# Layer normalisations of two batches moved into the preceding layer, at two places of an eight-layer kernel

## The chip, the cores and the metric

The kernel runs on one core of a Trainium2 chip. A core has TensorE (PE, matrix products; its weight loads are the row PEld), VectorE (DVE), ScalarE (ACT), GpSimd (POOL) and SyncE (SP, which issues DMAs), each with its own instruction queue; they meet at semaphores. The metric is the device time of one execution in microseconds (us); a comparison is made on medians of several executions.

## The reference, cut to what matters

A stream `x` of 4 batches, 512 tokens and 128 features passes through eight layers, each added to the stream after a layer normalisation of its input:

```python
x = x + _L2_attn_ref(_layernorm(x), ...)   # a decaying weighted average over tokens (RWKV)
x = x + _L2_ffn_ref(_layernorm(x), ...)    # expert-choice attention: 8 experts take 64 tokens each
x = x + _L3_attn_ref(_layernorm(x), ...)   # a state-space scan, with a norm and a residual of its own
x = x + _L3_ffn_ref(_layernorm(x), ...)    # 64 experts, 8 per token, capacity 32
...
def _layernorm(x, axis=-1, eps=1e-05):
    m = jnp.mean(x, axis=axis, keepdims=True)
    v = jnp.var(x, axis=axis, keepdims=True)
    return (x - m) / jnp.sqrt(v + eps)
```

Four layers come before these; the change touches none of them.

## The kernel before

The stream lies in SBUF as `core.X`, 128 tokens on the partitions, 16 tiles of 128x128; a batch is four tiles (`TB` = 4, `B` = 4). Each layer is a block with one program per engine. Between two layers all engines meet, GpSimd clears the semaphores of the finished layer one by one (`retire`, L142 is its meeting point), and they meet again. So nothing of a layer runs before the layer ahead of it has ended on all engines.

**LayerNorm.** `statistics` issues on VectorE four `bn_stats` (L68), a memset, four `bn_aggr` (L73) and one add of epsilon (L75). `root` is one GpSimd power -0.5 of 128x4 values (L97). `finish` waits for it, does one Newton step in four 128x4 operations, each of which waits for the last (L81, L83, L85, L87), and then writes four normalised tiles (L91). `vector` is `statistics` and then `finish`, so it stands still during the root.

**Layer 2 attention** (`layer2_attn`). VectorE's order is written by hand: for each batch `differences` (L342 to L352), `normalise(b+1)`, `quotient(b-1)` (L378, a reciprocal L381, L386), `sums(b)` (L364 to L372), `ln.statistics(b+2)`, `add(b-2)` (L171, the stream's addition). After the loop come `quotient(3)`, `add(2)`, `add(3)`. GpSimd does `last_difference(b)` (L228) and `output(b)`, four operations of 128x512 (L235, L239, L241, L244), which begin when L369 of `sums(b)` is done; `quotient(b)` needs the third of them. TensorE writes the output of batch b to PSUM (`write`, L307) when the quotient of b is there and the addition of b-1 has been made.

**Layer 2 ffn** (`layer2_ffn`). The first of its two blocks routes: VectorE normalises the four batches in a row into `xg`; for each batch TensorE turns four tiles (L2746), ScalarE copies them (L2728), TensorE multiplies them with the router (L2749) and ScalarE takes the exponential (L2733). When all four exponentials are there, VectorE goes on with the choice of 64 tokens per expert (L2766 onwards), all experts and batches at once.

**Layer 3 attention** (`layer3_attn`). VectorE, per batch: `second_root(b)` (L596 to L624, ending in the normalised `z`), `first_root(b+1)`, `scan(b-1)` (L636, L642), `keep(b)` (L630, which rewrites the stream), `add(b-1)`. TensorE, per batch: turn `z` (L548), two products (L556), then `write(b-1)` (L565).

**Layer 3 ffn** (`layer3_ffn`). The routing block: VectorE normalises batch 0, then for each batch normalises b+1 and works on the logits of b (L3250 onwards), which come over TensorE's turn (L3205), ScalarE's copy (L3189) and the router product (L3211):

```python
normalise(0)
for b in range(B):
    if b + 1 < B:
        normalise(b + 1)
    c = Chain(dve, vec, b * VEC)
    dve.wait_ge(logits_done, b + 1)
```

In both ffn layers GpSimd's roots stand among memsets, copies, an iota and a cast. A second block of each does the experts' work.

## Time and profile before

| | |
|---|---|
| Time, median of 3 executions | 1787.26 us (1782.83 to 1789.83) |
| Profiled execution | 1785.2 us, its span 1783.4 us |
| Busy share of the span | PE 80%, DVE 58%, ACT 45%, POOL 21% |
| Mean granted TensorE clock | 0.890 |
| Layer 2 attention (1349.5 to 1432) | 82.5 us, DVE busy 71.75 |
| Layer 2 ffn, routing (1435 to 1477) | 42 us, DVE busy 31.69, PE 12.54 |
| Layer 3 attention (1582 to 1626) | 44 us, DVE busy 30.79, PE 26.76 |
| Layer 3 ffn, routing (1628 to 1688) | 60 us, DVE busy 40.44, PE 20.40 |

The last four lines are stretches of the profiled execution, counted from its first instruction. TensorE's high share belongs mostly to the first 1340 us and to the two expert blocks; in the four stretches listed it is not the busiest engine.

### The profile page before, as it was taken

Reading aid. Unit: us, or ns where it says so; the run is one execution under the profiler, and the core shown is the slowest. Engines: PE = TensorE matmul, PEld = TensorE weight load, DVE = VectorE, ACT = ScalarE, POOL = GpSimd, SP = SyncE. Lnnn points to the kernel's source line nnn. Section 1 sums busy time; section 2 is a strip of 40 time slices with the busy share of each in tenths; the row PEclk is TensorE's granted clock in tenths of the full one; section 3 lists DMA queues with packets and bytes.
Section 4 is the critical chain, followed back from the end, with each engine's and each line's share of the span. In section 5 each row is a group of like instructions: output and inputs, shape, how many; then the busy total and the mean of one; then the engine's idle time right before and its main releaser. Section 6 shows DMA issues by size and latency. Waiting matters only on the chain. (4 is left out here: it accounts for less than half of the span.)

```text
span 1783.4 us, 29575 instructions
## 1 busy us (share of the span) xinstructions
PE 1418.9 (80%) x10353; PEld 995.6 (56%) x10353; DVE 1033.3 (58%) x3024; ACT 810.2 (45%) x1783; POOL 367.9 (21%) x554
## 2 busy tenths in 40 slices
PE   3868896898899888978999999987964437955397
PEld 1445553465666566656667666756961216833287
DVE  5646653788776677533555555653226964446543
ACT  1646663566656565525655655544641113311111
POOL 1212221543232324110000000042053410011130
PEclk7989997899999999989999999998996658965599
DMA  4322212000000000013000000023653000020110
GB/s 134 130 80 76 76 41 83 22 22 22 22 22 21 2 23 22 2 42 122 1 1 1 1 1 1 1 72 108 172 147 150 0 1 0 1 71 9 34 30 25
DMA packets 59854, 79.94 MB, mean 45 GB/s; under 512 B 8084, under 2 KB 48702, under 8 KB 57790
## 3 DMA queue, kind: packets, MB, share of 16 engines
q1 hardware_dynamic: 56570, 71.98, 13.7%
q0 software_dynamic: 2816, 5.77, 1.1%
q8 instruction: 86, 1.41, 0.4%
q14 instruction: 58, 0.48, 0.1%
q10 hardware_dynamic: 324, 0.30, 0.1%
HBM read 53.53 MB, written 17.04 MB: 40 GB/s over the span
## 5 line engine op out<-in xcount | busy, mean ns | idle before, releaser
L1622 DVE TENSOR_REDUCE L0a_neg_max<-L0a_psA 128x1 f32<-128x512 f32 (+3 forms) x256 | 109.2, 485 | 77.7 <-PE L0a_psA L1448 73.5
L1416 ACT ACTIVATE arena<-L0a_psB 128x512 f32<-128x512 f32 (+1 forms) x192 | 90.7, 524 | 61.4 <-PE L0a_psB L1473 61.2
L2476 PE MATMUL L0f_psR<-arena,L0f_hT 128*128 128x512 f32 x192 | 104.4, 646 | 13.8 <-ACT L0f_hT L2350 11.1
L2290 POOL TENSOR_TENSOR L0f_qk<-L0f_qk,L0f_part 128x512 f32<-128x512 f32 x64 | 81.0, 1266 | 148.8 <-DVE L0f_part L2558 148.8
L1832 ACT ACTIVATE L1a_probs<-L1a_psS,L1a_neg_max 128x512 f32<-128x512 f32 (+3 forms) x128 | 67.2, 528 | 70.8 <-DVE L1a_neg_max L2061 70.8
L1445 PE MATMUL L0a_psA<-L0a_k_stack,L0a_q_stack 96*128 96x512 bf16 (+3 forms) x256 | 68.5, 319 | 35.8 <-DMA L0a_k_stack<-L0a_k_rows 25.7
L2547 DVE TENSOR_REDUCE L0f_norms<-L0f_squares 128x8 f32<-128x512 f32 x64 | 43.7, 683 | 73.8 <-ACT L0f_squares L2355 73.7
L1927 PE MATMUL L1a_psS<-L1a_xT,L1a_proj 128*128 128x512 f32 (+3 forms) x256 | 85.0, 454 | 0.0
L1469 PE MATMUL L0a_psB<-L0a_q_stack,L0a_k_stack 99*128 99x512 bf16 (+3 forms) x256 | 66.3, 311 | 18.0 <-ACT L0a_q_stack L1408 18.0
L2297 POOL TENSOR_TENSOR L0f_qk<-L0f_qk,L0f_inv_norm 128x512 f32<-128x512 f32 x64 | 65.3, 1042 | 69.6 <-DVE L0f_inv_norm L2580 69.6
L1817 ACT ACTIVATE L1a_proj<-L1a_psJ 128x512 f32<-128x512 f32 x128 | 77.1, 602 | 3.4 <-PE L1a_psJ L1900 2.1
L1952 PE MATMUL L1a_psO<-L1a_probsT,L1a_proj 128*128 128x512 f32 (+3 forms) x256 | 77.5, 447 | 0.9 <-ACT L1a_probsT L1839 0.9
L1900 PE MATMUL L1a_psJ<-L1a_xT,L1a_folded 128*128 128x512 f32 x128 | 70.4, 632 | 9.2 <-ACT L1a_proj L1817 8.5
L2017 DVE SCALAR_TENSOR_TENSOR L1a_look<-L1a_th_look,const_f 128x512 f32<-128x512 f32 x32 | 22.2, 692 | 89.8 <-ACT L1a_th_look L1823 89.8
L2417 PE MATMUL L0f_psS<-arena 64*64 64x128 f32 (+1 forms) x1024 | 71.6, 273 | 0.0
L2417 PEld LDWEIGHTS L0f_psS<-arena 64*64 64x64 f32 x1024 | 56.0, 136 | 23.0 <-issue 23.0
L780 ACT ACTIVATE L1f_hT<-L1f_psH,arena 128x128 f32<-128x128 f32 x184 | 52.6, 368 | 31.6 <-PE L1f_psH L815 31.0
L1445 PEld LDWEIGHTS L0a_psA<-L0a_k_stack,L0a_q_stack 96*128 96x128 bf16 x256 | 25.9, 101 | 72.2 <-DVE L0a_neg_max L1622 21.4
L3356 PE MATMUL L3f_psC<-L3f_y,L3f_onehot 128*128 128x128 f32 x512 | 64.2, 281 | 0.8 <-DVE L3f_y L3422 0.8
L1952 PEld LDWEIGHTS L1a_psO<-L1a_probsT,L1a_proj 128*128 128x128 f32 x256 | 47.5, 196 | 28.8 <-issue 17.3
L3356 PEld LDWEIGHTS L3f_psC<-L3f_y,L3f_onehot 128*128 128x128 f32 x512 | 61.4, 197 | 3.2 <-issue 1.4
L2061 DVE TENSOR_REDUCE L1a_neg_max<-L1a_psS 128x1 f32<-128x512 f32 (+3 forms) x128 | 59.9, 488 | 3.3
(540 smaller groups left out, 3731.9 us busy)
## 6 DMA issues: line engine op xcount, KB each, us to landing
arena<-in_L1f_up SPq DMA_DIRECT2D x46, 258.0 KB, 2.5
arena<-in_L3f_gate_up SPq DMA_DIRECT2D x4, 1536.0 KB, 12.3
L0a_q_rows<-L0a_parts SPq DMA_DIRECT2D x36, 128.0 KB, 2.4
L0a_q_stack<-L0a_q_rows SPq DMA_DIRECT2D x48, 96.0 KB
L0a_k_stack<-L0a_k_rows SPq DMA_DIRECT2D x45, 96.0 KB
L0f_v_over<-L0f_v SPq DMA_DIRECT2D x8, 520.0 KB, 5.7
L0f_v_over<-L0f_v SPq DMA_DIRECT2D x8, 390.0 KB, 3.8
arena<-in_L1a_qkv SPq DMA_DIRECT2D x1, 3072.0 KB, 10.4
```

The costliest lines, as they stand in the source:

```text
L1416: act.activation(probs[:, n % PSLOTS, unit_at[u]:unit_at[u] + unit_width_t(u)], psB[:, u, 0:unit_width_t(u)], ACT.Exp).then_inc(probs_read ...
L1445: pe.matmul(psA[:, m % 2, at:at + (i + 1) * P], q_stack[0:ROWS, n % KEEP, i * P:(i + 1) * P], k_stack[0:ROWS, n % KEEP, 0:(i + 1) * P], st ...
L1622: last = dve.tensor_reduce(neg_max[:, n % 2, i:i + 1], psA[:, m % 2, at:at + (i + 1) * P], AX, ALU.max, negate=True)
L1817: act.activation(proj[:, h % RING, kind, :], psJ[:, kind % 2, :], ACT.Copy, scale=SCALE if kind == AC else 1.0).then_inc(proj_ready, 1)
L1832: last = act.activation(probs[:, u, at:at + (i + 1) * P], psS[:, u, at:at + (i + 1) * P], ACT.Exp, bias=neg_max[:, i:i + 1], accum_out=sum ...
L1900: last = pe.matmul(ps, weights, tokens_of(b * H + h), start=True, stop=True)
L1927: pe.matmul(psS[:, u, at:at + (i + 1) * P], proj[:, h % RING, AC, i * P:(i + 1) * P], tokens_of(b * H + h)[:, 0:(i + 1) * P], start=True, ...
L1952: last = pe.matmul(psO[:, k * P:S], proj[:, h % RING, VO, k * P:(k + 1) * P], probsT[:, k, k * P:S], start=h == 0 and k == 0, stop=h == H ...
L2290: pool.tensor_tensor(at, at, part[:, n % 2, :], ALU.add).then_inc(added_swapped, 1)
L2417: last = pe.matmul(psS[half * WIN:(half + 1) * WIN, odd, c * P + k0:(c + 1) * P], qT[r, i, c, q_at:q_at + WIN], kT[r, i, c, k_at:k_at + P ...
L2476: last = pe.matmul(ps, hT[:, t * P:(t + 1) * P], w["wqkv"][:, l, "qkv".index(kind), :], start=True, stop=True)
L3356: last = pe.matmul(psC[:, t // 4, (t % 4) * P:(t % 4 + 1) * P], onehot[:, j % 2, t * P:(t + 1) * P], y[:, j, :], start=j == 0 and t % 4 == ...
```

## The change

An object `Carried` holds the normalised copy `xg`, the LayerNorm buffers and three semaphores of a later layer, and lives while the layer ahead of it runs. Its semaphores are not in the list that `retire` clears. `AHEAD` = 2 batches are normalised early. In `layer2_attn` the statistics of batch 0 follow `differences(3)`, their end follows `sums(3)`, the statistics of batch 1 follow `add(1)` and their end follows `add(2)`; GpSimd takes the roots after `last_difference(3)` and after `output(3)`. In `layer3_attn` the statistics of batch 0 follow `add(1)`, their end and the statistics of batch 1 follow `keep(3)`, and the end of batch 1 follows `scan(3)`. The ffn layers begin their own normalising with batch 2; `layer2_ffn` also has the memset of `xg` ahead of the root now.

```diff
@@ class LayerNorm
-    def __init__(self, nc, ctx, name, core):
+    def __init__(self, nc, ctx, name, core, semaphore=None):
+        semaphore = semaphore or core.semaphore
...
+class Carried:
+    AHEAD = 2
+    def __init__(self, nc, ctx, core, name, tiles, row):
+        self.xg = ctx.enter_context(nc.sbuf_tensor(name + "_xg", [P, tiles, row], F32))
+        self.ln = LayerNorm(nc, ctx, name + "_ln", core, core.lasting)
...
+    def statistics(self, dve, b):
+        self.ln.statistics(dve, b, self.x(b))
+    def finish(self, dve, b):
+        self.ln.finish(dve, b, self.x(b), self.normal(b))
+    def root(self, pool, b):
+        self.ln.root(pool, b)
...
@@ layer2_attn, GpSimd
                 for b in range(B):
                     last_difference(b)
+                    if b == B - 1:
+                        core.sparse.root(pool, 0)
                     output(b)
                     if b + 2 < B:
                         ln.root(pool, b + 2)
+                core.sparse.root(pool, 1)
@@ layer2_attn, VectorE
                     differences(b)
+                    if b == B - 1:
+                        dve.wait_ge(added, 1)
+                        core.sparse.statistics(dve, 0)
...
                     sums(b)
                     if b + 2 < B:
                         ln.statistics(dve, b + 2, tokens(b + 2))
+                    if b == B - 1:
+                        core.sparse.finish(dve, 0)
                     if b >= 2:
                         add(b - 2)
+                dve.wait_ge(added, 2)
+                dve.wait_ge(core.sparse.ln.ready, TB)
+                core.sparse.statistics(dve, 1)
                 quotient(B - 1)
                 add(B - 2)
+                core.sparse.finish(dve, 1)
                 add(B - 1)
@@ layer3_attn, GpSimd, at the end
+                for b in range(core.last.AHEAD):
+                    core.last.root(pool, b)
@@ layer3_attn, VectorE
                     keep(b)
+                    if b == B - 1:
+                        core.last.finish(dve, 0)
+                        dve.wait_ge(core.last.ln.ready, TB)
+                        dve.wait_ge(added, 2)
+                        core.last.statistics(dve, 1)
                     if b >= 1:
                         add(b - 1)
+                    if b == B - 2:
+                        dve.wait_ge(added, 1)
+                        core.last.statistics(dve, 0)
                 scan(B - 1)
+                core.last.finish(dve, 1)
                 add(B - 1)
@@ layer2_ffn
-                    ln.root(pool, 0)
                     pool.memset(xg[:, NT:NT + TB, :], 0.0)
+                    ln.root(pool, AHEAD)
...
-                    for b in range(1, B):
+                    for b in range(AHEAD + 1, B):
                         ln.root(pool, b)
...
-                    for b in range(B):
+                    for b in range(AHEAD, B):
                         ln.vector(dve, b, lambda t: core.X[:, b * TB + t, :], lambda t: xg[:, b * TB + t, 0:D])
@@ layer3_ffn
-                    ln.root(pool, 0)
...
-                    ln.root(pool, 1)
...
-                    for b in range(2, B):
+                    for b in range(AHEAD, B):
                         ln.root(pool, b)
...
-                    normalise(0)
                     for b in range(B):
-                        if b + 1 < B:
+                        if AHEAD <= b + 1 < B:
                             normalise(b + 1)
```

## Rows read from the trace of the kernel before

**Rows 1.** Stretch: length; busy PE, PEld, DVE, ACT, POOL; PEclk, DMA share, GB/s.

```profile
1435.00:1477.00 42.00, 12.54 (x24) 3.31 (x25) 31.69 (x103) 4.74 (x8) 6.41 (x11) 0.50 0.00 1
```

**Rows 2.** Timeline, VectorE, layer 2 attention: start, us, operation, [idle before <- releaser].

```profile
1379.97 0.68 DVE L378 SCALAR_TENSOR_TENSOR L2a_out_den<-L2a_gate,L2a_out_den 128x512 f32<-128x512 f32 x1
...
1410.37 1.66 DVE L378 SCALAR_TENSOR_TENSOR L2a_out_den<-L2a_gate,L2a_out_den 128x512 f32<-128x512 f32 x1
...
1419.48 0.68 DVE L171 TENSOR_TENSOR X<-X,L2a_psY 128x512 f32<-128x512 f32 x1
1422.64 1.73 DVE L378 SCALAR_TENSOR_TENSOR L2a_out_den<-L2a_gate,L2a_out_den 128x512 f32<-128x512 f32 x1 [2.48 <-POOL L2a_out_den L241]
...
1431.32 0.69 DVE L171 TENSOR_TENSOR X<-X,L2a_psY 128x512 f32<-128x512 f32 x1 [2.23 <-PE L2a_psY L307]
```

**Rows 3.** Timeline, GpSimd, end of layer 2 attention.

```profile
1410.21 1.27 POOL L228 TENSOR_TENSOR L2a_diff<-L2a_top,L2a_peak 128x512 f32<-128x512 f32 x1
1419.13 1.09 POOL L235 TENSOR_TENSOR L2a_part<-L2a_diff,L2a_num 128x512 f32<-128x512 f32 x1 [7.65 <-DVE L2a_num L369]
...
1422.57 1.26 POOL L244 TENSOR_TENSOR L2a_out_num<-L2a_out_num,L2a_part 128x512 f32<-128x512 f32 x1
```

**Rows 4.** Timeline, all engines: two operations that lasted longer than their like.

```profile
1372.23 0.85 DVE L75 TENSOR_SCALAR L2a_ln_spread<-L2a_ln_meanvar 128x4 f32<-128x4 f32 x1
...
1408.41 1.72 POOL L244 TENSOR_TENSOR L2a_out_num<-L2a_out_num,L2a_part 128x512 f32<-128x512 f32 x1
```

**Rows 5.** Timeline, VectorE, routing of layer 2 ffn.

```profile
1435.34 0.48 DVE L2761 MEMSET L2f_score<- 128x512 f32 x1 [3.33 <-PEq L142]
...
1443.57 0.16 DVE L81 TENSOR_TENSOR L2f_ln_corr<-L2f_ln_guess 128x4 f32<-128x4 f32 x1 [1.14 <-POOL L2f_ln_guess L97]
...
1445.39 0.87 DVE L68 BATCH_NORM_STATS2 L2f_ln_stats<-X 128x6 f32<-128x128 f32 x4
...
1458.09 0.43 DVE L2766 TENSOR_SCALAR L2f_score<-L2f_score 128x512 f32<-128x512 f32 x1 [3.75 <-ACT L2f_score L2733]
```

**Rows 6.** Timeline, TensorE, the two routing stretches and layer 3 attention.

```profile
1453.63 1.24 PE L2746 MATMUL L2f_psT<-const_f,L2f_xg 128*128 128x128 f32 x4 [0.63 <-DVE L2f_xg L91]
1455.56 1.87 PE L2749 MATMUL L2f_psL<-L2f_xT,w_L2f_router 128*8 128x512 f32 x2 [0.69 <-ACT L2f_xT L2728]
...
1613.63 1.16 PE L548 MATMUL L3a_psT<-const_f,L3a_z 128*128 128x128 f32 x4 [2.19 <-DVE L3a_z L624]
...
1634.00 1.15 PE L3205 MATMUL L3f_psT<-const_f,L3f_xg 128*128 128x128 f32 x4 [8.46 <-DVE L3f_xg L91]
1635.90 1.97 PE L3211 MATMUL L3f_psL<-w_L3g_router,L3f_xT 128*128 128x64 f32 x8 [0.75 <-ACT L3f_xT L3189]
```

**Rows 7.** Timeline, VectorE, layer 3 attention.

```profile
1588.46 0.86 DVE L585 BATCH_NORM_STATS2 L3a_stats<-X 128x6 f32<-128x128 f32 x4
...
1589.85 0.16 DVE L596 TENSOR_TENSOR L3a_corr<-L3a_guess 128x4 f32<-128x4 f32 x1
...
1621.10 0.69 DVE L171 TENSOR_TENSOR X<-X,L3a_psY 128x512 f32<-128x512 f32 x1 [4.22 <-PE L3a_psY L565]
...
1625.58 0.69 DVE L171 TENSOR_TENSOR X<-X,L3a_psY 128x512 f32<-128x512 f32 x1 [2.16 <-PE L3a_psY L565]
```

**Rows 8.** Timeline, GpSimd, two roots in layer 3 attention.

```profile
1588.63 1.98 POOL L481 TENSOR_TENSOR L3a_guess<-L3a_spread,const_f 128x4 f32<-128x4 f32 x2 [1.67 <-DVE L3a_spread L615]
```

**Rows 9.** Timeline, VectorE, routing of layer 3 ffn.

```profile
1628.67 0.87 DVE L68 BATCH_NORM_STATS2 L3f_ln_stats<-X 128x6 f32<-128x128 f32 x4 [2.41 <-PEq L142]
...
1640.65 0.41 DVE L3250 TENSOR_REDUCE L3f_neg_max<-L3f_psL 128x4 f32<-128x256 f32 x1
```

**Rows 10.** TensorE alone: stretch, length, busy (count), clock, DMA share, GB/s.

```profile
1385.00:1387.00 2.00, 2.00 (x5) 0.75 0.02 4
...
1696.00:1700.00 4.00, 4.00 (x28) 0.50 0.20 59
...
1720.00:1724.00 4.00, 4.00 (x45) 1.00 0.00 0
```

More of the change, by code:

```diff
@@ L55, in __init__ @@
         self.rstd = ctx.enter_context(sb(name + "_rstd", [P, TB], F32))
-        self.step = core.semaphore(ctx, name + "_step")
-        self.rooted = core.semaphore(ctx, name + "_rooted")
-        self.ready = core.semaphore(ctx, name + "_ready")
+        self.step = semaphore(ctx, name + "_step")
+        self.rooted = semaphore(ctx, name + "_rooted")
+        self.ready = semaphore(ctx, name + "_ready")
     def vector(self, dve, n, src, dst):
@@ L97, in root, with x, normal @@
         pool.tensor_tensor(self.guess[:, :], self.spread[:, :], self.minus_half, ALU.pow).then_inc(self.rooted, 1)
+class Carried:
[3 more added lines that the diff above has]
+        self.ln = LayerNorm(nc, ctx, name + "_ln", core, core.lasting)
+        self.core = core
+    def x(self, b):
+        return lambda t: self.core.X[:, b * TB + t, :]
+    def normal(self, b):
+        return lambda t: self.xg[:, b * TB + t, 0:D]
+    def statistics(self, dve, b):
[4 more added lines that the diff above has]
+        self.ln.root(pool, b)
 class Core:
@@ L138, in semaphore, with lasting @@
         return sem
+    def lasting(self, ctx, name):
+        return self.ctx.enter_context(self.nc.semaphore(name))
     def retire(self):
@@ L2688, in sem @@
             return core.semaphore(ctx, "L2f_" + name)
-        ln = LayerNorm(nc, ctx, "L2f_ln", core)
+        ln, xg = core.sparse.ln, core.sparse.xg
+        AHEAD = core.sparse.AHEAD
         w = core.w["L2f"]
-        xg = sb("xg", [P, NT + TB, G])
         xT = sb("xT", [P, S])
@@ L3109, in sem @@
             return core.semaphore(ctx, "L3f_" + name)
-        ln = LayerNorm(nc, ctx, "L3f_ln", core)
+        ln, xg = core.last.ln, core.last.xg
+        AHEAD = core.last.AHEAD
         w = core.w["L3f"]
         rows = nc.dram_tensor("L3f_rows", (T + 1, ROW), F32, kind="Internal").ap()
-        xg = sb("xg", [P, NT, ROW])
         empty = sb("empty", [1, ROW])
@@ L3553, in program @@
                 core.retire()
-        for layer in (layer2_attn, layer2_ffn, layer3_attn):
-            layer(nc, core)
-            core.retire()
+        with ExitStack() as second:
+            core.sparse = Carried(nc, second, core, "L2f", NT + TB, D + 64)
+            for layer in (layer2_attn, layer2_ffn):
+                layer(nc, core)
+                core.retire()
+        core.last = Carried(nc, ctx, core, "L3f", NT, D + 64)
+        layer3_attn(nc, core)
+        core.retire()
         layer3_ffn(nc, core)
```

## The prediction

> **What bounds the kernel now.** I read the page first: TensorE is busy for 80% of the span, which would make changes on VectorE look worthless. The busy table by stage corrects that. In the routing stretch of layer 2 ffn VectorE is busy for 31.69 of 42 us and TensorE for 12.54, at a clock of 0.50 [rows 1]. The share of the whole span says nothing here; each of the four stretches that the change touches has to be read by its own timeline. There I looked for two things: what stands at the head of a stretch before the engines' chain can begin, and where in the layer ahead VectorE stands idle.
>
> The heads are pure waits for normalised data. In layer 2 ffn VectorE starts at 1435.34 and takes up the choice of tokens at 1458.09, 22.75 us later [rows 5]. A normalisation fills most of that: TensorE waits for `xg` before each turn, 0.63 us before the last [rows 6]. In layer 3 ffn VectorE starts at 1628.67, TensorE's first turn at 1634.00 after waiting for `xg`, and the first work on logits at 1640.65, 11.98 us from the start [rows 6, 9].
>
> In the layers ahead there is idle time at the very end: 2.48 us before the last L378 and 2.23 us before the last addition in layer 2 attention [rows 2], 4.22 and 2.16 us before the last two additions in layer 3 attention [rows 7]. Elsewhere layer 2 attention leaves VectorE little idle time (71.75 of 82.5 us busy), so what is put there is paid in full unless it takes the place of a stall.
>
> **The units.** `statistics` and what follows it: from 1588.46 to 1589.85, 1.39 us [rows 7]. `finish` without a stall: from 1443.57 to 1445.39, 1.82 us [rows 5]; four tile writes of it are about 1.0, the four small operations 0.8. The root costs VectorE 1.14 us of idle time where it is waited for at once [rows 5]; moved, it lies between the two halves and costs nothing, for the work between them covers it.
>
> **Layer 2 attention: +3.6 us.** First insertion, `statistics(0)` at 1410.37, +1.39. But the L378 that now stands there took 1.66 us where its like took 0.68, since GpSimd's L228 ran until 1411.48 [rows 2, 3]. Behind the statistics, of which only the last operation is of a kind that was held [rows 4], and that one comes after 1411.48, L378 begins at 1411.76, after L228, and is 0.98 shorter. Net +0.41. The root that GpSimd now takes ahead of `output(3)` lies in its idle 7.65 us [rows 3].
>
> Second insertion, `finish(0)`, at 1419.48 + 0.41 = 1419.89. By idle time alone it would fit: additional work of 1.82 + 1.39 up to the last L378, against 2.48 of idle and the 1.05 by which that L378 is stretched. But it falls on GpSimd's four 128x512 operations, which run without a pause from 1419.13 to 1423.83 [rows 3], now 1419.54 to 1424.24. A 128x4 operation, L75, took 0.85 us where the L81 of its size took 0.16 [rows 4, 5], and an L244 took 1.72 where another took 1.26 [rows 3, 4]: the two engines hold each other up, an operation at a time, and take turns. `finish(0)` has four operations that each wait for the last, so between two of them GpSimd can start its next one. Four dependent operations against four long ones: the last small one is through at about 1424.27. Then tile writes 1.02, `add(1)` 0.61, `statistics(1)` 1.39, L378 0.68: its end is at 1427.97 instead of 1424.37. That is +3.6. Without any hold-up it would be +0.4 (L378 would still wait for L244). If GpSimd's second root too stood in the way, 1.0 more: +4.6. I take +3.6, since just these kinds of operations were held [rows 4].
>
> What is queued behind on VectorE: `add(1)` comes 5.8 us later, and TensorE's `write(2)` waits for it, but `add(2)`, which needs that, comes only after the late quotient. The third piece, `finish(1)`, stands between `add(2)` and `add(3)`, in the 2.23 idle us [rows 2]; GpSimd is done by then, 1.82 fits, 0 us. Without that cover it would cost 1.82.
>
> The Trainium skill (page "SBUF — State Buffer", section "Who interferes with whom") speaks against this place: a VectorE instruction with two SBUF inputs contends with a GpSimd instruction that reads SBUF, and the loser waits for the whole instruction. L81, L83 and L87 are of that kind. By the rule the layer costs +3.6, by idle time alone +0.4; the trace agrees at L244, which gave way to VectorE.
>
> **Layer 2 ffn, routing: -6.85 us.** TensorE can turn batch 0 at once. A batch costs it 1455.56 - 1453.63 = 1.93 us from turn to router product and 1.87 for that, 3.80 in a row; from the last turn to VectorE's L2766 it was 1458.09 - 1453.63 = 4.46 [rows 5, 6]. 3 x 3.80 + 4.46 + 0.05 = 15.9 instead of 22.75. TensorE sets the pace only if batches 2 and 3 come in time: VectorE had its second batch done 1445.39 - 1435.34 = 10.05 us after the start [rows 5], and the second it now does, batch 3, is wanted at 3 x 3.80 = 11.4. 1.35 us to spare; GpSimd's memset and copies stand ahead of the roots in nearly the old order.
>
> **Layer 3 attention: +1.4 us.** `statistics(0)` comes after `add(1)` and ahead of `second_root(3)`, on whose `z` TensorE waits 2.19 us [rows 6]: on the path, +1.39. `finish(0)` and `statistics(1)`, 1.82 + 1.39 = 3.21, stand in the 4.22 idle us before `add(2)`, and `finish(1)`, 1.82, in the 2.16 before `add(3)` [rows 7]: 0 us. These idle times are waits for TensorE, which shifts as a whole. If the cover of `finish(1)` were gone, +1.8. GpSimd's roots have only 128x4 values: two of them ran from 1588.63 for 1.98 us while L596 at 1589.85 took its plain 0.16 [rows 7, 8], so roots hold nothing up.
>
> **Layer 3 ffn, routing: -8.05 us.** The turn starts at once; 1635.90 - 1634.00 = 1.90 to the product, 1.97 for it, 0.05 to L3250 [rows 6]: 3.92 instead of 11.98. Batch 1 is ready too, and from there the loop has its old order. The iota and the cast on GpSimd now come at once and are over, after under 4 us, when VectorE starts.
>
> **The clearing of semaphores: -0.2.** 30 semaphores stood between layer 2 attention and ffn, where VectorE was idle for 3.33 us, and 23 between layer 3's halves, 2.41 us [rows 5, 9]: at most 0.13 each. Layer 2 ffn clears three fewer: 0 to 0.4.
>
> Sum: 3.6 - 6.85 + 1.4 - 8.05 - 0.2 = -10.1 us. The profiled execution of 1785.2 (span 1783.4 and 1.8 around it) becomes 1775.1; it lay 2.1 below the median, so the median is put at 1787.26 - 10.1 = 1777.2.
>
> **Rivals.**
> - *No hold-up in layer 2 attention.* VectorE slips its small operations between GpSimd's. For it: they touch four values per partition. Against: [rows 4]. -13.3, 1774.0. Chance 0.10.
> - *TensorE's clock rises in the denser routing.* It is busy for 3.11 of 3.80 us there. A clock of 0.75 over 1385 to 1387 is a rise in the middle of a gapless run [rows 10]; the whole routing stretch had 0.50 [rows 1], with pauses as now. At the high level each batch saves up to 1.55 us, until batch 3's end at 10.05 sets the pace; the last product then ends the chain near 12.7. 3.2 us more gain: 1774.0. Chance 0.09.
> - *Roots hold VectorE up after all*, once at L378 and once at L596 of batch 3, 1.0 each: 1779.2. Against: [rows 7, 8]. Chance 0.06.
> - *The gain is not there*: TensorE isn't ready at the head, or the two covers of `finish(1)` fail, or both. Around 1783, chance 0.04.
> - *The other side: slower.* The expert blocks start after other pauses and their clock rises later. At 0.50 TensorE does 28 matmuls in 4 us, at 1.00 45 [rows 10]: a microsecond at the low level loses 0.38. To end 0.5% (8.9 us) above the old time, 19.0 us must be lost: 50 us more at the low level, more than half of one expert block. From that point it decides; 1796. Against: the pause ahead of each block is unchanged. Chance 0.03.
>
> **How the numbers follow.** The forecast has 0.68, with a range of its own of 1774.8 to 1779.2, from the 0.4 and 1.0 either way in the terms and about 1.5 in the median. Change and no change can be told apart from about 0.5%, 8.9 us, so below 1778.3 it is faster. The forecast is only 1.1 us beyond that: three quarters of its chance is faster, 0.51, and 0.17 within. With the first two rivals, 0.70 faster; with the third and fourth, 0.27 the same; 0.03 slower. The range leaves out the tails of the last two: 1772.8 to 1780.5.
>
> **What would show it.** In the new trace: L378 of batch 2 without its stretch; in `finish(0)` of layer 2 attention L81 to L87 at 0.5 to 1.3 us each instead of 0.16, and L378 of batch 3 ending 3.6 us later; L2766 about 15.9 us after the start of its stretch with clock 0.50; L596 of batch 3 in layer 3 attention after 1.4 us of statistics and the idle time before the last two additions nearly filled; L3250 3.9 us after the start. Wrong would be: no stretched small operations (more gain), a turn in layer 2 ffn that waits for `xg` (less), or TensorE not starting within a few tenths.

## The result and the profile after

| | before | changed |
|---|---|---|
| median of six runs, us | 1787.18 (1782.83 to 1789.99) | 1772.49 (1763.73 to 1777.94) |
| ratio | | 0.9918 [0.9891, 0.9945] |
| profiled execution, us | 1785.2 | 1773.98 |
| its span, us | 1783.4 | 1771.8 |

The changed kernel is faster by 0.8%. The forecast of 1777.2 lies inside the interval of the ratio (0.9945 x 1787.2 = 1777.4), but the median lies 0.3 us below the lower end of the range, 1772.8. So the range missed, on the side of more gain.

The first thing to read is the span cut at the same marks in both traces. The marks are the first copy of the turned batch in layer 2 attention, the first write of `score` and its reciprocal in layer 2 ffn, the first statistics and the last scan of layer 3 attention, and the first maximum of logits (L3250 of before, L3300 after) in layer 3 ffn. "Rest" runs from there to the end. The table is worked out from the timelines of each trace; all times are us.

```
                to L2    L2 attn   L2 ffn    L2 ffn choice  L3 attn  to first  rest
                attn               routing   and experts             maximum
before          1356.7   78.7      23.2      125.8          37.8     18.4      142.8
changed         1357.7   82.2      15.7      124.2          38.6     10.4      143.1
```

The two stretches that were to shrink did, by 7.55 and 8.04 us; the two that pay grew, by 3.48 and 0.79; together -11.3. "Choice and experts" shrank by 1.7, of which 0.2 is the clearing of semaphores; the remainder is taken up under the runs of the kernel before. Outside its span the changed kernel takes 2.2 us where the kernel before takes 1.8, which the last part comes back to. Line numbers have moved: L75 of before is now L76, L81 to L87 are L82 to L88, the tile writes L92, L171 is L201, L378 is L411, L2766 is L2819.

**Layer 2 attention.** The timeline of VectorE in the changed kernel, in the last batch (start, duration, then the instruction, then idle time before it and what ended it). This trace is 1.0 us later here than that of before.

```profile
1412.72 0.17 DVE L76 TENSOR_SCALAR L2f_ln_spread<-L2f_ln_meanvar 128x4 f32<-128x4 f32 x1
1412.81 0.69 DVE L411 SCALAR_TENSOR_TENSOR L2a_out_den<-L2a_gate,L2a_out_den 128x512 f32<-128x512 f32 x1
...
1420.95 0.76 DVE L82 TENSOR_TENSOR L2f_ln_corr<-L2f_ln_guess 128x4 f32<-128x4 f32 x1
1421.74 1.01 DVE L84 TENSOR_TENSOR L2f_ln_corr<-L2f_ln_corr,L2f_ln_spread 128x4 f32<-128x4 f32 x1
1422.79 0.17 DVE L86 TENSOR_SCALAR L2f_ln_corr<-L2f_ln_corr 128x4 f32<-128x4 f32 x1
1422.99 1.10 DVE L88 TENSOR_TENSOR L2f_ln_rstd<-L2f_ln_corr,L2f_ln_guess 128x4 f32<-128x4 f32 x1
1424.13 2.02 DVE L92 TENSOR_SCALAR L2f_xg<-X,L2f_ln_meanvar,L2f_ln_rstd 128x128 f32<-128x128 f32 x4
...
1428.19 0.69 DVE L411 SCALAR_TENSOR_TENSOR L2a_out_den<-L2a_gate,L2a_out_den 128x512 f32<-128x512 f32 x1
...
1434.31 1.12 DVE L92 TENSOR_SCALAR L2f_xg<-X,L2f_ln_meanvar,L2f_ln_rstd 128x128 f32<-128x128 f32 x4
1435.82 0.69 DVE L201 TENSOR_TENSOR X<-X,L2a_psY 128x512 f32<-128x512 f32 x1 [0.40 <-PE L2a_psY L340]
```

And the timeline of GpSimd over the same time:

```profile
1420.60 1.09 POOL L265 TENSOR_TENSOR L2a_part<-L2a_diff,L2a_num 128x512 f32<-128x512 f32 x1 [6.23 <-DVE L2a_num L402]
1421.65 1.09 POOL L269 TENSOR_TENSOR L2a_out_den<-L2a_diff,L2a_den 128x512 f32<-128x512 f32 x1
1422.82 1.26 POOL L271 TENSOR_TENSOR L2a_out_den<-L2a_out_den,L2a_diff 128x512 f32<-128x512 f32 x1
1424.04 1.26 POOL L274 TENSOR_TENSOR L2a_out_num<-L2a_out_num,L2a_part 128x512 f32<-128x512 f32 x1
```

Read the ends against each other. L82 ends at 1421.71, L265 of GpSimd at 1421.69. L84 ends at 1422.75, L269 at 1422.74. L88 ends at 1424.09, L271 at 1424.08. Each small operation that was held ends as a GpSimd operation ends; L86 slipped into the gap between L269 and L271 at its plain 0.17. Then the first tile write was held by L274, which makes the group 2.02 long where the one at 1434.31 takes 1.12. L411 of batch 3 ends at 1428.88; less the offset of 1.03 that is 1427.85, and 1424.37 before [rows 2]: +3.5. The stretch of L378 in batch 2 [rows 2] is gone, 0.69 now. `finish(1)` is covered: 0.40 us of idle time is left before the last addition. (The first row says that the L76 of `statistics(0)` was not held.)

**Layer 2 ffn, routing.** TensorE, VectorE, and the busy table of the stretch (start:end, length, busy time and instructions of PE, PEld, DVE, ACT and POOL, then the granted clock) in the changed kernel:

```profile
1439.86 1.09 PE L2799 MATMUL L2f_psT<-const_f,L2f_xg 128*128 128x128 f32 x4 [4.08 <-PEq L172]
1441.70 1.88 PE L2802 MATMUL L2f_psL<-L2f_xT,w_L2f_router 128*8 128x512 f32 x2 [0.75 <-ACT L2f_xT L2781]
1443.50 1.12 PE L2799 MATMUL L2f_psT<-const_f,L2f_xg 128*128 128x128 f32 x4
1445.31 1.87 PE L2802 MATMUL L2f_psL<-L2f_xT,w_L2f_router 128*8 128x512 f32 x2 [0.69 <-ACT L2f_xT L2781]
...
1450.72 1.12 PE L2799 MATMUL L2f_psT<-const_f,L2f_xg 128*128 128x128 f32 x4
```

```profile
1439.85 0.48 DVE L2814 MEMSET L2f_score<- 128x512 f32 x1 [3.34 <-PEq L172]
...
1455.05 0.43 DVE L2819 TENSOR_SCALAR L2f_score<-L2f_score 128x512 f32<-128x512 f32 x1 [5.31 <-ACT L2f_score L2786]
```

```profile
1439.85:1455.05 15.20, 11.72 (x24) 3.24 (x24) 7.20 (x37) 4.74 (x8) 4.26 (x9) 0.50 0.01 2
```

No turn waits for `xg` any more; only ScalarE's copy stands between turn and product. The cycle is 1443.50 - 1439.86 = 3.64 the first time and 3.61 after, where the forecast had 3.80. VectorE takes up the choice 15.20 us after the start instead of 22.75 [rows 5].

**Layer 3.** The timeline of VectorE from the last batch of layer 3 attention to the first maximum in layer 3 ffn, and the one of TensorE:

```profile
1617.19 0.69 DVE L201 TENSOR_TENSOR X<-X,L3a_psY 128x512 f32<-128x512 f32 x1 [0.23 <-PE L3a_psY L609]
...
1621.53 0.69 DVE L201 TENSOR_TENSOR X<-X,L3a_psY 128x512 f32<-128x512 f32 x1 [0.22 <-PE L3a_psY L609]
1628.70 0.42 DVE L3300 TENSOR_REDUCE L3f_neg_max<-L3f_psL 128x4 f32<-128x256 f32 x1 [6.49 <-PE L3f_psL L3262]
```

```profile
1610.35 1.15 PE L592 MATMUL L3a_psT<-const_f,L3a_z 128*128 128x128 f32 x4 [3.62 <-DVE L3a_z L668]
...
1624.78 1.09 PE L3256 MATMUL L3f_psT<-const_f,L3f_xg 128*128 128x128 f32 x4 [3.29 <-PEq L172]
1626.62 1.97 PE L3262 MATMUL L3f_psL<-w_L3g_router,L3f_xT 128*128 128x64 f32 x8 [0.75 <-ACT L3f_xT L3240]
```

TensorE waits 3.62 us for `z` where it waited 2.19 [rows 6]: the statistics of 1.39 us are on the path, as forecast. Everything else of the two normalisations is covered: 0.23 and 0.22 us of idle time are left before the last two additions, where 4.22 and 2.16 stood [rows 7]. In layer 3 ffn the first maximum comes 1628.70 - 1624.78 = 3.92 us after the turn starts.

Part of what this stretch lost was hold-up by GpSimd too, which the forecast did not price. In the kernel before, VectorE's small operations of batches 0 and 1 ran beside GpSimd's iota and cast (VectorE, then GpSimd):

```profile
1631.68 1.59 DVE L85 TENSOR_SCALAR L3f_ln_corr<-L3f_ln_corr 128x4 f32<-128x4 f32 x1
...
1637.15 1.83 DVE L81 TENSOR_TENSOR L3f_ln_corr<-L3f_ln_guess 128x4 f32<-128x4 f32 x1 [1.13 <-POOL L3f_ln_guess L97]
```

```profile
1631.42 1.82 POOL L3176 IOTA L3f_onehot<- 128x2048 int32 x1
...
1637.08 1.88 POOL L3180 CAST L3f_count<-L3f_onehot 128x2048 f32<-128x2048 int32 x1
```

L85 ends at 1633.27 and L81 at 1638.98, within 0.03 us of the ends of the iota and the cast; their plain durations are 0.17 and 0.16. So 1.42 + 1.67 = 3.1 of the 8.04 us were stalls in the chain of VectorE that led to the first maximum. Whether moving the iota and the cast alone would have saved them was not tried.

### The profile page after: what moved, and what is told of

Its sections match the earlier page's. It is cut to its first block and busy times, and to the rows that moved or that the text cites. A ratio compares the mean times of both kernels' runs of the same rounds, so it can differ in the third digit from the quotient of the medians.

```text
span 1771.8 us, 29574 instructions
## 1 busy us (share of the span) xinstructions
PE 1420.1 (80%) x10353; PEld 996.8 (56%) x10353; DVE 1031.4 (58%) x3024; ACT 809.9 (46%) x1783; POOL 368.7 (21%) x554
## 5 line engine op out<-in xcount | busy, mean ns | idle before, releaser
L2529 PE MATMUL L0f_psR<-arena,L0f_hT 128*128 128x512 f32 x192 | 103.8, 640 | 13.9 <-ACT L0f_hT L2403 11.1
## 6 DMA issues: line engine op xcount, KB each, us to landing
arena<-in_L3f_gate_up SPq DMA_DIRECT2D x4, 1536.0 KB, 12.3
arena<-in_L1a_qkv SPq DMA_DIRECT2D x1, 3072.0 KB, 10.1
```

The costliest lines, as they stand in the source:

```text
L2529: last = pe.matmul(ps, hT[:, t * P:(t + 1) * P], w["wqkv"][:, l, "qkv".index(kind), :], start=True, stop=True)
```

## The experiments

Kernels that are compared with each other ran on one chip together, beside runs of the kernel before (25 of them for the changed kernel again, the two halves and the better order; 17 for the two single moves; 14 for the last two). Single executions scatter: over the 62 runs of the kernel before that kernels were compared with, the standard deviation is 4.5 us, from 1774.9 to 1794.3, with a mean of 1785.4 and a median of 1786.0. A difference of means of 12 against 25 runs is therefore known to about 3 us, and step costs of 1 to 4 us have to be read from traces, not from times.

The first three, and the two further traces of the kernel before, deal with the question that the result left: the steps, as the traces show them, come to 11.3 us, and the medians of six differ by 14.7. Either the steps are all of it and the remainder is scatter of executions, or the change gives something more elsewhere.

**The changed kernel once more**, with no edit, for the scatter.

> The changed kernel once more, unaltered. Theory A (the gain is what the moved normalisations give, and the rest is spread between executions): the ratio settles nearer to 0.993, a gain of 12 to 13 us, within the interval of 9.8 to 19.5 us that the first comparison left. Theory B (a further gain of several us belongs to the change, since TensorE's clock comes out higher in it): 14 to 15 us again, and a mean granted clock above that of the kernel before in every run.

Measured: 1774.14 (1764.09 to 1777.95, 8 runs) against 1785.88, ratio 0.9934 [0.9909, 0.9958]. The stretches came out as before, to 0.1 us: 82.2, 15.7, 124.1, 38.6, 10.4. With the six runs of the result there are 14: mean 1772.3, median 1774.0. Against the first 31 runs of the kernel before (mean 1785.4) the gain is 13.1 ± 2.9 us at 95%. The 11.3 us lie in that interval, and so do the 14.7. The other theory's sign, a granted clock above that of the kernel before in every run, did not show: 0.893 to 0.900 against 0.881 to 0.896. But its mean over the 14 runs is higher, 0.895 against 0.890. To take 11.6 us at a clock of 0.50 out of the span raises the mean by itself to about 0.892 (an estimate from these numbers), so a small further gain that goes with the clock is neither shown nor ruled out.

**The half for layer 2 ffn alone.** Taken out of the changed kernel:

```
-        core.last = Carried(nc, ctx, core, "L3f", NT, D + 64)
         layer3_attn(nc, core)
...
-                        core.last.finish(dve, 0)
-                        core.last.statistics(dve, 1)
...
-                core.last.finish(dve, 1)
```

and layer 3 ffn makes all four normalisations itself again.

> Only the half that carries layer 2 ffn's first two batches; layer 3 as before. By the two traces that lie side by side: +3.5 in layer 2 attention, -7.55 in the routing, -0.2 for the semaphores, so 4.3 us of gain from these steps, 1783. Theory B: 6 us or more, since the expert block behind it was 1.3 to 1.5 us shorter too. Rival (nothing is gained at this place, for the hold-up by GpSimd eats it): 0 to 1 us.

Measured: 1782.07 (1776.94 to 1784.76, 12 runs), ratio 0.998 [0.9958, 1.0002]; by means a gain of 3.8 ± 2.5 us. The trace has layer 2 attention at 82.2 as in the changed kernel and layer 3 untouched (37.8 and 18.4). But its routing stretch took 13.1 instead of 15.7. TensorE and the busy table in that kernel:

```profile
1443.38 1.12 PE L2788 MATMUL L2f_psT<-const_f,L2f_xg 128*128 128x128 f32 x4
1445.18 1.02 PE L2791 MATMUL L2f_psL<-L2f_xT,w_L2f_router 128*8 128x512 f32 x2 [0.69 <-ACT L2f_xT L2770]
1446.14 0.66 PE L2788 MATMUL L2f_psT<-const_f,L2f_xg 128*128 128x128 f32 x4
...
1448.89 1.10 PE L2788 MATMUL L2f_psT<-const_f,L2f_xg 128*128 128x128 f32 x4 [0.36 <-DVE L2f_xg L92]
```

```profile
1439.70:1445.00 5.30, 4.01 (x10) 1.54 (x10) 3.93 (x19) 1.65 (x3) 3.27 (x8) 0.53 0.01 3
1445.00:1448.00 3.00, 2.11 (x8) 0.61 (x8) 1.75 (x13) 1.31 (x3) 1.02 (x1) 1.00 0.00 0
```

From 1445 the clock is 1.00: the product takes 1.02 instead of 1.87, the turn 0.66 instead of 1.12, and now the turn of batch 3 waits for `xg`, as the rival of the rising clock said. That execution shows the rival's mechanism: VectorE takes up the choice 12.64 us after the start, where the rival had 12.7, and that is 2.6 us earlier than in the changed kernel. The code of this stretch is that of the changed kernel, whose two traces show 0.50 throughout, as do the three of kernels below that leave this stretch alone (`finish(0)` earlier, the statistics moved, the better order). Up to the rise TensorE did the same in both: idle for 4.08 us, then turn, product, turn in 1.09, 1.88 and 1.12. So the rise does occur in this stretch, in one of six executions, and what sets it off was not found.

**The half for layer 3 ffn alone.** Taken out of the changed kernel:

```
-                        core.sparse.statistics(dve, 0)
...
-                        core.sparse.finish(dve, 0)
...
-                core.sparse.statistics(dve, 1)
...
-                core.sparse.finish(dve, 1)
...
-                    for b in range(AHEAD, B):
+                    for b in range(B):
```

> Only the half that carries layer 3 ffn's first two batches. +1.4 in layer 3 attention, -8.05 in the routing: 6.65 us of gain, near 1780.5. In the trace the first L3250-like reduction 4 us after the routing's start. Theory B: 8 us or more.

Measured: 1776.56 (1770.81 to 1781.75, 12 runs), ratio 0.995 [0.9932, 0.9969]; by means a gain of 8.5 ± 2.9 us. Layer 2 is as before (78.7 and 23.2), layer 3 as in the changed kernel (38.7 and 10.3). The two halves together give 3.8 + 8.5 = 12.3 us (± 3.8), the whole 13.1 ± 2.9: no sign that they give more together. The steps give 11.0 to 11.5 us by the traces, and the times don't contradict it. (4.3 and 6.65 were expected of the halves; both lie within what was measured.) The larger half is the one in layer 3, which pays little in the layer that carries it.

**The kernel before, twice more**, with no edit, for the stretch of choice and experts, which was 125.8 in the first trace of before and 124.2 after.

> The kernel before, unaltered, for a second trace of it. If the spread between executions comes from stretches that the change does not touch, the four stretches that it touches keep their lengths within 1 us (22.75 us to L2766, 11.98 us to L3250), while the time up to layer 2 attention (1349.5 us) and the expert blocks differ by several us.

> As before_look1, a third trace of the kernel before: the touched stretches the same within 1 us, the time up to layer 2 attention and the expert blocks different.

Measured: 1787.15 and 1785.67 us, spans 1785.3 and 1783.9. The stretch is 124.0 in both, and 126.4 in the kernel with the layer 3 half alone, whose code is the same there; in the changed kernel and its variants it goes from 124.1 to 125.6. So the 1.7 us are scatter, but for the 0.2. Layer 3 attention, too, is 37.3 in both and 37.8 in the first trace. Against these two the changed kernel stands at +3.48, -7.56, +1.34 and -8.03, with -0.2 for the semaphores: -11.0 us.

**`finish(0)` earlier.** The theory of the hold-up says that it is GpSimd's four operations that cost, not the work. So `finish(0)` was put where GpSimd is idle, some 5 us ahead of them:

```
+                    if b == B - 1:
+                        core.sparse.finish(dve, 0)
                     sums(b)
                     if b + 2 < B:
                         ln.statistics(dve, b + 2, tokens(b + 2))
-                    if b == B - 1:
-                        core.sparse.finish(dve, 0)
```

> The changed kernel with one piece of work moved: in layer 2 attention the end of batch 0's normalisation stands ahead of sums(3), when GpSimd is idle, instead of behind it, beside GpSimd's four operations. If GpSimd holds the small operations up: each lasts 0.16 us instead of 0.8 to 1.1, the last quotient's first operation ends 2.2 us later than in the kernel before instead of 3.5, and layer 2 ffn starts 1.2 us earlier than in the changed kernel. If they are slow for another reason: they stay at 0.8 to 1.1 us, and the layer is longer, since all of it is now on the path.

Measured: 1771.88 (1767.33 to 1775.05, 6 runs) against 1786.62, ratio 0.9924 [0.9897, 0.9951]. The timelines of VectorE and of GpSimd:

```profile
1413.68 0.16 DVE L88 TENSOR_TENSOR L2f_ln_rstd<-L2f_ln_corr,L2f_ln_guess 128x4 f32<-128x4 f32 x1
1413.88 1.11 DVE L92 TENSOR_SCALAR L2f_xg<-X,L2f_ln_meanvar,L2f_ln_rstd 128x128 f32<-128x128 f32 x4
...
1420.37 1.11 DVE L76 TENSOR_SCALAR L2f_ln_spread<-L2f_ln_meanvar 128x4 f32<-128x4 f32 x1
1421.49 1.73 DVE L411 SCALAR_TENSOR_TENSOR L2a_out_den<-L2a_gate,L2a_out_den 128x512 f32<-128x512 f32 x1
```

```profile
1420.20 1.26 POOL L271 TENSOR_TENSOR L2a_out_den<-L2a_out_den,L2a_diff 128x512 f32<-128x512 f32 x1
1421.42 1.26 POOL L274 TENSOR_TENSOR L2a_out_num<-L2a_out_num,L2a_part 128x512 f32<-128x512 f32 x1
```

The same small operations take 0.15 to 0.17 here and the tile writes 1.11. Layer 2 attention is 81.0 long: +2.3, against +3.5, where +2.2 was expected. The hold-up hasn't gone, it has moved: now L76 (1.11 for 0.17) and L411 (1.73 for 0.69, as before the change) meet GpSimd. The work in it costs what idle time allows, the collisions the remainder. The difference of 1.2 us is too small for the times to show.

**The statistics of layer 3 attention ahead of the addition.** If their 1.39 us are on the path because `z` waits behind them, they cost nothing in the time in which VectorE waits for the product anyway:

```
+                    if b == B - 2:
+                        dve.wait_ge(added, 1)
+                        core.last.statistics(dve, 0)
                     if b >= 1:
                         add(b - 1)
-                    if b == B - 2:
-                        dve.wait_ge(added, 1)
-                        core.last.statistics(dve, 0)
```

> The changed kernel with one other piece moved: in layer 3 attention the statistics of batch 0 stand ahead of add(1), in idle time, instead of behind it. If they were on the path: 1.4 us less from the layer's first statistics to its last scan than in the changed kernel, and TensorE's wait for z of batch 3 back at 2.2 us. If TensorE's own chain hid them: no difference.

Measured: 1775.02 (1765.41 to 1781.33, 12 runs), ratio 0.9939 [0.9917, 0.9961]. TensorE's row in that kernel:

```profile
1609.64 1.15 PE L592 MATMUL L3a_psT<-const_f,L3a_z 128*128 128x128 f32 x4 [2.19 <-DVE L3a_z L668]
```

The wait is back at 2.19, the very value of before [rows 6], and the layer is 36.8 long instead of 38.6. Of these 1.8 us 1.4 are the wait; 0.3 come from L609, which took 1.16 instead of 1.44 at a clock of 1.00 instead of 0.79. That the statistics were on the path is shown. The time doesn't show it: 1775.0 is no better than the changed kernel's, and a saving of 1.4 us is below what 12 runs resolve.

**A better order in both layers.** This kernel ran with the first group; the two moves above take it apart. It has the statistics of layer 3 attention ahead of the addition, and in layer 2 attention `finish(0)` moved to behind the last quotient, next to `finish(1)`, so that of the moved work only statistics meet GpSimd; each of the two batches has its own small tiles for that:

```
-                    if b == B - 1:
-                        core.sparse.finish(dve, 0)
                     if b >= 2:
                         add(b - 2)
                 dve.wait_ge(added, 2)
-                dve.wait_ge(core.sparse.ln.ready, TB)
                 core.sparse.statistics(dve, 1)
-                quotient(B - 1)
                 add(B - 2)
+                quotient(B - 1)
+                core.sparse.finish(dve, 0)
                 core.sparse.finish(dve, 1)
                 add(B - 1)
```

> Both halves, with other places for the moved work. Layer 2 attention: batch 0 and 1 have LayerNorm buffers and semaphores of their own, the statistics of batch 1 follow add(1), add(2) comes ahead of the last quotient, and both ends of the normalisations come after that quotient, when GpSimd is done. Layer 3 attention: the statistics of batch 0 stand ahead of add(1), in its 2.9 idle us, instead of behind it. If the hold-up by GpSimd's four operations and the 1.4 us on the path of layer 3 attention are the two costs of the change: layer 2 attention +1.2 instead of +3.5 and layer 3 attention 0 instead of +1.4, 3.7 us faster than the changed kernel. If the small operations are not held by GpSimd but cost this much anywhere: only 1.4 faster.

Measured: 1768.75 (1766.31 to 1776.15, 6 runs), ratio 0.9922 [0.9893, 0.995]; by means a gain of 14.9 ± 3.8 us. VectorE in that kernel:

```profile
1418.60 1.11 DVE L76 TENSOR_SCALAR L2f_ln_spread<-L2f_ln_meanvar 128x4 f32<-128x4 f32 x1
...
1420.22 1.23 DVE L429 SCALAR_TENSOR_TENSOR L2a_out_den<-L2a_gate,L2a_out_den 128x512 f32<-128x512 f32 x1
```

Layer 2 attention is 79.9 long, 2.3 less than in the changed kernel and 1.2 more than before, as expected, and layer 3 attention 36.8, 1.8 less. Two collisions are left: L76 with 1.11 for 0.17 and L429 with 1.23 for 0.69. The mean is the best of all kernels, but its interval overlaps that of the changed kernel's; that this order is the better one rests on the two traces' 4.0 us, not on the times.

**One batch ahead instead of two.** The forecast says that TensorE sets the pace of the routing stretch only because batches 2 and 3 come in time. With batch 0 alone carried over, VectorE would set it:

```
-                core.sparse.root(pool, 1)
...
-                core.sparse.statistics(dve, 1)
...
-                core.sparse.finish(dve, 1)
...
+            core.sparse.AHEAD = 1
```

> The changed kernel with one batch instead of two carried into layer 2 ffn (two into layer 3 ffn as before). If TensorE's chain of four batches sets the routing's length when two are carried, and VectorE's normalisations when fewer are: VectorE's three normalisations end at 14.5 us, L2766 comes 18.3 us after the start instead of 15.2, and layer 2 attention is 1.4 us shorter than in the changed kernel (no second statistics ahead of the last quotient), so 1.7 us slower than the changed kernel. If one batch were enough to start TensorE's chain early: L2766 at 15.2 us and 1.4 us faster than the changed kernel.

Measured: 1774.89 (1765.86 to 1780.74, 10 runs) against 1785.87, ratio 0.9937 [0.9911, 0.9964]. TensorE and VectorE:

```profile
1450.18 1.25 PE L2794 MATMUL L2f_psT<-const_f,L2f_xg 128*128 128x128 f32 x4 [0.65 <-DVE L2f_xg L92]
...
1454.61 1.25 PE L2794 MATMUL L2f_psT<-const_f,L2f_xg 128*128 128x128 f32 x4 [0.63 <-DVE L2f_xg L92]
```

```profile
1459.08 0.43 DVE L2814 TENSOR_SCALAR L2f_score<-L2f_score 128x512 f32<-128x512 f32 x1 [3.75 <-ACT L2f_score L2781]
```

Every turn after the first waits for `xg` again, the cycle is 4.43, and VectorE takes up the choice 17.85 us after the start (18.3 was expected), 2.65 later than with two batches. Layer 2 attention is 1.5 shorter. So the second batch is worth 2.6 - 1.5 = 1.1 us. This kernel also shows the mis-sized term: a turn that waits for its tiles takes 1.25, since it starts when the first of the four is there. One whose tiles are all there takes 1.09 to 1.12. The time, 11 us below the kernel before, can't tell this kernel from the one with two batches.

**Turns one batch ahead of the products**, on top of the better order: with two halves of `psT` and `xT`, TensorE turns batch b + 1 while ScalarE copies batch b.

```
+                    turn_batch(0)
                     for b in range(B):
+                        if b + 1 < B:
+                            turn_batch(b + 1)
                         pe.wait_ge(xt_ready, b + 1)
```

> The reordered kernel, and in the routing of layer 2 ffn TensorE turns batch b+1 ahead of the router product of b, ScalarE copies it ahead of the exponential of b; two buffers for each. It takes the 0.7 us waits for ScalarE out of TensorE's chain. If TensorE's chain sets the length: the pace passes to VectorE's batch 3, done 9.9 us after the start, and L2766 comes at about 14.3 us instead of 15.2, up to 1 us earlier if the clock rises. If VectorE sets it already: no change at 15.2.

Measured: 1773.0 (1769.59 to 1776.81, 5 runs), ratio 0.9916 [0.9887, 0.9945]. TensorE:

```profile
1448.44 1.33 PE L2822 MATMUL L2f_psT<-const_f,L2f_xg 128*128 128x128 f32 x4 [0.65 <-DVE L2f_xg L92]
1449.70 1.88 PE L2830 MATMUL L2f_psL<-L2f_xT,w_L2f_router 128*8 128x512 f32 x2
1452.97 1.24 PE L2822 MATMUL L2f_psT<-const_f,L2f_xg 128*128 128x128 f32 x4 [1.40 <-DVE L2f_xg L92]
1454.15 2.63 PE L2830 MATMUL L2f_psL<-L2f_xT,w_L2f_router 128*8 128x512 f32 x4
```

TensorE's weight loads for the last two products, and the busy table of the whole stretch:

```profile
1454.15 0.10 PEld L2830 LDWEIGHTS L2f_psL<-L2f_xT,w_L2f_router 128*8 128x8 f32 x2 [0.22 <-issue]
1454.90 0.10 PEld L2830 LDWEIGHTS L2f_psL<-L2f_xT,w_L2f_router 128*8 128x8 f32 x2 [0.65 <-ACT L2f_xT L2798]
```

```profile
1444.03:1457.44 13.41, 10.69 (x24) 3.42 (x24) 6.96 (x38) 4.74 (x8) 4.29 (x9) 0.50 0.01 2
```

The wait for VectorE takes the place of most waits for ScalarE: 1.40 us before the turn of batch 3. VectorE takes up the choice 13.41 us after the start (14.3 was expected), 1.8 less than in the changed kernel. The four matmuls of the last two products took 2.63 us together, where two took 1.88 earlier. That is not a faster clock: it is 0.50 throughout, and each of the eight matmuls of L2830 took 1.02 to 1.06, as in the changed kernel. The product of batch 3 began at 1454.90, while that of batch 2 ran until 1456.03, and both took their 1.88 (ScalarE's exponentials follow at 1456.06 and 1456.82); the two ran side by side for 1.13 us. They write different rows of `psL`; why they can overlap was not tested. VectorE normalises a batch in 4.4 to 4.5 us, slower than TensorE's 3.61, so a faster TensorE gives little more. The time shows no gain over the better order (1768.75, on another chip), and 1.8 us would be too little for 5 runs to show.

## Why the prediction was right and where it was wrong

| step | forecast | trace | |
|---|---|---|---|
| layer 2 attention | +3.6 | +3.5 | held operations, confirmed by `finish(0)` moved |
| layer 2 ffn, routing | -6.85 | -7.55 | cycle 3.61, not 3.80 |
| layer 3 attention | +1.4 | +0.8 to +1.4 | on the path, confirmed by the statistics moved |
| layer 3 ffn, routing | -8.05 | -8.04 | 3.1 of it hold-up by GpSimd |
| semaphores | -0.2 | -0.2 | |
| sum over the span | -10.1 | -11.0 to -11.5 | |
| outside the span | 0 | +0.35 | in every run with the layer 3 half |

**The mechanisms.** Each stood where the forecast put it. In layer 2 attention L411 of batch 3 ended at 1427.85 (offset taken off), and 1427.97 was forecast. The one detail that differed is that L86 slipped through and the first tile write was held in its place. In layer 3 attention the whole 1.4 us show against the two further traces of before; against the first trace 0.6 of it was given back, since L609 took 1.44 us where its like took 2.07, at a clock of 0.79 instead of 0.50 (in the two further traces one L565 took 1.56, so there the two sides are alike). The clearing of semaphores can be read from the last addition of layer 2 ffn to the first statistics of layer 3 attention: the addition came 4.48 us earlier than before, the statistics 4.70.

**The price of a collision.** The Trainium skill (page "SBUF — State Buffer", section "Who interferes with whom") says that an instruction of VectorE with two SBUF inputs contends with a GpSimd instruction that reads SBUF, and that the one that comes second waits for the whole instruction of the other. The trace agrees for L82, L84 and L88, of two inputs, with 0.76, 1.01 and 1.10 us, and 0.15 and 0.16 for the same instructions where GpSimd was idle. The forecast drew only on that part of the section. It says too that a tensor_scalar can contend, in a mode that uses both ports. The traces agree there too: L76, which took 1.11 for 0.17 in three of the kernels, L85 of before beside the iota and the tile writes L92 with 2.02 for 1.12 are of that operation. They don't agree for GpSimd's root, which reads SBUF too: L596, of two inputs, took its plain 0.16 beside one [rows 7, 8]. By its own rows the forecast had counted L75 and L85 among those that can be held; the tile writes it left at their plain 1.02.

**The step that failed** has two parts, and the second decides; a third, small one works against them.

The first is a term of the sum. "A batch costs it 1455.56 - 1453.63 = 1.93 us from turn to router product" was read from a turn that waited for its tiles [rows 6]. It starts with the first of the four and trickles on with VectorE's tile writes. With all four there, turn and copy take 1.80 to 1.81 us, measured in the changed kernel. The remaining 0.06 or so per cycle is overlap: the product's record ends at 1441.70 + 1.88 = 1443.58, and the next turn starts at 1443.50. The cycle is 3.61 instead of 3.80, and over three cycles and the last turn that is 0.7 us. The measured sum over the span has 0.9 to 1.4 us more than the forecast's.

The second is "about 1.5 in the median". Three runs of before were shown, 7.0 us apart. From the 62 that there are now, the standard deviation of one execution is 4.5 us, so a median of six moves by some 2 us, and the median of three against which it was set by about 3. The forecast was tied to 1787.26, though the profiled execution by itself gave 1775.1, and the median over 62 runs is 1786.0. A range of the same width around 1786.0 - 10.1 = 1775.9 would have begun at 1771.5 and held the result.

The third is "1.8 around it", taken over unchanged without a reason. Every kernel with the layer 3 half takes 2.1 to 2.2 us outside its span, 0.35 more.

Together: -10.6 to -11.1 us from 1786.0 leads to 1775.4 to 1774.9, and the median of all 14 runs of the changed kernel is 1774.0. The result of 1772.49 was drawn from six of these and lies under it. So of the 4.7 us between forecast and result 0.5 to 1.0 are gain that the sum lacked, some 1.3 the high median of three, and the remainder, 2 to 3, is about the scatter of a median of six. It isn't shown to belong to the change, and with 13.1 ± 2.9 by the times it isn't excluded either.

**The rivals.** No hold-up in layer 2 attention, roots that hold VectorE up, slower by the experts' clock, and a missing gain were all ruled out by the first trace and the times. Two rivals had 1774.0, nearer the measured 1772.49 than the forecast, and neither took place in the changed kernel's traces: the number alone would have picked a wrong cause. The rise of the clock in the denser routing is real all the same: the trace of the layer 2 half shows it over most of the stretch. It was ranked as something that would happen or not. It is a matter of the execution, worth 2.6 us in the one of six where it came, and belonged into the range.

**Where the scatter comes from.** The time up to layer 2 attention, code that no kernel here touches, goes from 1353.2 to 1364.1 us over the twelve traces. The busy tables over most of layer 0 ffn (300 to 790 us), first of the kernel with turns ahead (1364.1 us to layer 2 attention), then of the one with `finish(0)` earlier (1353.2):

```profile
300.00:790.00 490.00, 432.57 (x3554) 292.94 (x3555) 345.44 (x884) 276.04 (x442) 159.63 (x142) 0.92 0.08 21
```

```profile
300.00:790.00 490.00, 427.14 (x3580) 289.99 (x3580) 346.24 (x882) 275.16 (x442) 160.75 (x143) 0.95 0.08 18
```

The same window, the same code, a granted clock of 0.92 and 0.95. Over the 56 runs of the kernel before whose mean clock is on record, time and clock have a correlation of -0.78, so the clock goes with most of the scatter; what makes it differ from one execution to the next was not found. Also open is why kernels with the layer 3 half take 2.1 to 2.2 us beside their span where the others take 1.8.

## What to carry to other kernels

Work that waits at the head of a stretch is worth moving into the layer ahead even where the share of busy time says nothing, but price it row by row: what lands in a wait is free (in three places here), what lands beside GpSimd's gapless 128x512 operations costs up to one of those per small operation (three held ones lasted 2.87 us instead of 0.48). Take a duration for the new state from an instruction whose inputs were all there; one that waits for its inputs piece by piece is longer than it will be. Read a faster clock from the clock column, not from a short row of several instructions, for these can overlap. And before a range is given, see how far single executions lie apart: with 7 us between three of them, a median of six isn't known to 1.5.

## What the runs showed of the hardware beyond the forecast

- The hold-up between VectorE and GpSimd goes by turns, one instruction of each: with both busy, three of four small operations in a row ended within 0.02 us of the end of a GpSimd operation, and the fourth slipped through at 0.17 us in the gap between two of them. GpSimd lost nothing in that place: its four operations took 1.09, 1.09, 1.26 and 1.26, at the same distances as before the change.
- A GpSimd operation that only writes holds a small one of VectorE too: L85, a tensor_scalar on 128x4 values, took 1.59 us beside the iota (1.58 in a second trace), and 0.17 alone.
- GpSimd's root on 128x4 values held nothing in the places seen: L411, which began 0.16 us ahead of one, took its plain 0.69, and the reciprocals beside roots their 3.35.
- TensorE's turn of four 128x128 tiles takes 1.09 to 1.12 us at the low clock level and 0.66 at the high one; the router product of two matmuls 1.88 and 1.02.
- The same stretch of code ran at a clock of 0.50 in five traces, and at 1.00 for its last 7.8 us in a sixth.
- Two router products (eight weight columns each) overlapped on TensorE for 1.13 us at a clock of 0.50 without either taking longer than its 1.88.
